# First attention: the three value projections take turns with the score maxima

**Trace summary.** How to read it: one execution, slowest core, us unless ns; L and a number is a source line. 1 busy time by engine, 2 the same in 40 slices (tenths; PEclk the granted TensorE clock), 3 DMA queues, 4 the chain that set the end, 5 groups by cost and what they waited for, 6 DMA issues and landing times. The chain is left out here.

```text
span 2527.7 us, 36695 instructions
## 1 busy us (share of the span) xinstructions
PE 2232.6 (88%) x13376; PEld 1396.6 (55%) x13376; DVE 1576.7 (62%) x3383; ACT 1105.8 (44%) x2321; POOL 395.8 (16%) x463
## 2 busy tenths in 40 slices
PE   5989889888899984997888888888888799999999
PEld 2545445544445543774555655665665466666665
DVE  6364555555555543555465566566655599999997
ACT  4555555444455551333333343334333344444444
POOL 0011111110100000002212223112110122222222
PEclk7988888888888887998798898999998799999999
DMA  4000100010000000111000000000000111111111
GB/s 140 10 24 16 25 21 23 19 53 19 21 21 19 16 16 27 55 52 41 16 11 13 22 23 25 14 11 10 17 14 7 62 59 49 52 56 61 62 62 37
DMA packets 63014, 82.31 MB, mean 33 GB/s; under 512 B 12446, under 2 KB 57174, under 8 KB 60406
## 3 DMA queue, kind: packets, MB, share of 16 engines
q1 hardware_dynamic: 54836, 63.59, 8.6%
q0 software_dynamic: 5168, 14.51, 1.8%
q10 hardware_dynamic: 2834, 1.88, 0.3%
HBM read 50.16 MB, written 13.83 MB: 25 GB/s over the span
## 5 line engine op out<-in xcount | busy, mean ns | idle before, releaser
L1904 ACT ACTIVATE s_arena<-bank,s_m_b 128x371 f32<-128x371 f32 x512 | 254.7, 571 | 266.8 <-PE bank L1856 266.8
L1930 DVE TENSOR_TENSOR s_arena<-s_arena 128x742 f16<-128x742 f32 x256 | 282.7, 1104 | 8.8
L794 PE MATMUL bank<-s_arena,s_V 128*128 128x371 f32 (+1 forms) x768 | 265.7, 481 | 13.8 <-ACT s_arena L920 13.8
L794 PEld LDWEIGHTS bank<-s_arena,s_V 128*128 128x128 f32 (+1 forms) x768 | 140.0, 191 | 97.9 <-issue 29.1
L996 DVE TENSOR_REDUCE s_Mx<-bank 128x2 f32<-128x742 f32 x192 | 172.1, 925 | 25.6 <-PE bank L762 23.6
L1928 DVE CAST s_arena<-s_arena 128x742 f16<-128x742 f32 x256 | 143.2, 559 | 47.7 <-ACT s_arena L1904 47.7
L1854 PE MATMUL bank<-s_arena,s_up_hi 128*128 128x371 f16 x512 | 165.3, 323 | 6.8 <-DMA s_arena<-yT_lo_all 6.8
L1957 POOL TENSOR_TENSOR s_arena<-s_arena 128x371 f32<-128x371 f32 x112 | 113.7, 1015 | 348.7 <-DVE s_arena L1939 348.7
L1855 PE MATMUL bank<-s_arena,s_up_hi 128*128 128x371 f16 x512 | 165.1, 323 | 0.0
L1856 PE MATMUL bank<-s_arena,s_up_lo 128*128 128x371 f16 x512 | 165.1, 323 | 0.0
L762 PE MATMUL bank<-s_arena 64*128 64x371 f16 x384 | 124.4, 426 | 45.4 <-DVE s_Mx L996 42.1
(11 more groups left out here) (300 smaller groups left out, 4762.7 us busy)
## 6 DMA issues: line engine op xcount, KB each, us to landing
s_arena<-gateT_all SPq DMA_DIRECT2D x16, 1484.0 KB, 6.6
s_arena<-s_arena SPq DMA_DIRECT2D x160, 96.0 KB, 2.1
s_down<-in_m_W POOLq DMA_DIRECT2D x3, 2048.0 KB, 8.0
s_arena<-sorted_x SPq DMA_DIRECT2D x54, 64.0 KB, 1.8
sorted_y<-s_arena SPq DMA_DIRECT2D x54, 64.0 KB, 1.5
s_rows_in<-in_x SPq DMA_DIRECT2D x14, 187.5 KB, 2.4
s_h0T<-s_arena SPq DMA_DIRECT2D x128, 1.5 KB
s_Wo<-in_m_W POOLq DMA_DIRECT2D x8, 256.0 KB, 3.1
```

The costliest lines, as they stand in the source:

```text
L794: n = mm(bank[:, z.b + 3, 0:T], z.V[0:ROWS[k], k, hd // 2, D0 * (hd % 2):D0 * (hd % 2) + 2 * D0], z.P[0:ROWS[k], hd % 2, k, :], start=k == ...
L1904: nc.scalar.activation(d.hid[:, c, :], hid_bank(n, c), ACT.Gelu_apprx_tanh, bias=res["m1_b1"][:, e, c:c + 1]).then_inc(s["gelu_done"], 1)
L1930: v.tensor_tensor(d.hid_lo[:, some, :], d.hid[:, some, :], d.hid_hi[:, some, :], ALU.subtract)\
```

**Old kernel.**

| | before |
|---|---|
| time, median of 3 (lowest to highest) | 2525.73 us (2525.12 to 2527.98) |
| the profiled execution: time, span | 2529.46 us, 2527.7 us |
| mean granted TensorE clock | 0.895 of full speed |
| PE busy | 2232.6 us, 88% of the span |
| DVE busy | 1576.7 us, 62% |
| ACT busy | 1105.8 us, 44% |
| POOL busy | 395.8 us, 16% |
| one value tile's copy out of PSUM on ACT (L889) | 597 ns |

**Task.**

```python
q, k, v = (proj(Wq), proj(Wk), proj(Wv))          # h normalized, 128 -> 8 heads x 64
dots = jnp.einsum('bhqd,bhkd->bhqk', q, k) * scale
attn = jax.nn.softmax(dots, axis=-1)
out = jnp.einsum('bhqk,bhkd->bhqd', attn, v)
out = out.transpose(0, 2, 1, 3).reshape(b, n, INNER)
out = jnp.einsum('bne,ce->bnc', out, Wo)
return out + x
```

**Change tried.** The three value tiles leave `qkv` and enter `maxima`. That stage now has 15 turns in place of 12, on the same two pairs of banks in alternation; turns 1, 6 and 11 are value tiles (one bank of the pair is used), the others are pairs of score tiles. A turn waits until what stood in its pair two turns earlier was read: by ScalarE's copy for a value tile (`v_ready`), by VectorE's reduction for maxima (`max_done`). The wait for all three value tiles in front of the first maxima is gone. `WORK` follows, and so the planned order of both slots on all engines is made anew.

```diff
@@ -150,11 +150,27 @@
 
 
 TURN = ((1,), (("PE", .9), ("ACT", .5)))
+
+
+TURNS = 5 * NT
+
+
+def value_tile(j):
+    return j % 5 == 1
+
+
+def maximum(j):
+
+    t, k = divmod(j, 5)
+    return 4 * t + (k - 1 if k else 0)
+
+
 WORK = {
     "tdnn": [((1,), (("PE", 3.1), ("ACT", .5))), ((1,), (("SP", .05), ("PE", .9), ("ACT", .5)))],
     "norm0": [((1,), (("DVE", 2.2), ("POOL", .6), ("DVE", 1.1))), TURN, ((1,), (("DVE", 1.1),))],
-    "qkv": ring(H0, 4, (("PE", .48), ("ACT", .97), ("SP", .05), ("DVE", 1.1))) + [((4,), (("PE", .65), ("ACT", .6)))] * NT,
-    "maxima": [((1, 4), (("PE", .33), ("DVE", .92)))] + ring(H0 * NT // 2, 2, (("PE", .33), ("DVE", .92)), start=1)
+    "qkv": ring(H0, 4, (("PE", .48), ("ACT", .97), ("SP", .05), ("DVE", 1.1))),
+    "maxima": [((1, 2), (("PE", .33), ("DVE", .92)))]
+    + [((2,), (("PE", .65), ("ACT", .6)) if value_tile(j) else (("PE", .33), ("DVE", .92))) for j in range(1, TURNS)]
     + [((1, 2), (("PE", .5), ("ACT", 2.7)))],
     "heads": attention0(),
     "out0": [((8,), (("DVE", 1.3),)), ((1, 6), (("PE", .8), ("DVE", .6))), ((2, 7), (("PE", .8), ("DVE", .6))),
@@ -742,26 +758,26 @@
                         mm3(bank[:, z.b + i % 4, 0:TP], weights("Wk" if i % 2 else "Wq", np.s_[:, tile(i // 2)]), x)\
                             .then_inc(s["qk_psum"], 1)
                         yield
-                    for t in range(NT):
-                        pe.wait_ge(s["qk_hi"], z.at("qk_hi", 2 * t + 10))
-                        pe.wait_ge(s["qk_lo"], z.at("qk_lo", 2 * t + 10))
-                        mm3(bank[:, z.b + t, :], (x[0][:, tile(t)], x[1][:, tile(t)]), weights("Wv", np.s_[:, :]))\
-                            .then_inc(s["v_psum"], 1)
-                        yield
 
                 def maxima(z):
                     s = z.s
+                    x = z.hT_hi, z.hT_lo
                     pe.wait_ge(s["qk_hi"], z.at("qk_hi", 2 * H0))
                     pe.wait_ge(s["qk_lo"], z.at("qk_lo", 2 * H0))
-                    pe.wait_ge(s["v_ready"], z.at("v_ready", NT))
-                    for i in range(H0 * NT // 2):
-                        if i >= 2:
-                            pe.wait_ge(s["max_done"], z.at("max_done", i - 1))
-                        for a in range(2):
-                            hd, t = divmod(2 * i + a, NT)
-                            n = mm(bank[:, z.b + 2 * (i % 2) + a, 0:T], z.QS[0:D0, hd, tile(t)], z.KS[0:D0, hd, 0:T],
-                                   start=True, stop=True)
-                        n.then_inc(s["smax_psum"], 1)
+                    for j in range(TURNS):
+                        b = z.b + 2 * (j % 2)
+                        if j >= 2 and value_tile(j - 2):
+                            pe.wait_ge(s["v_ready"], z.at("v_ready", j // 5 + 1))
+                        elif j >= 2:
+                            pe.wait_ge(s["max_done"], z.at("max_done", maximum(j - 2) + 1))
+                        if value_tile(j):
+                            t = j // 5
+                            mm3(bank[:, b, :], (x[0][:, tile(t)], x[1][:, tile(t)]), weights("Wv", np.s_[:, :])).then_inc(s["v_psum"], 1)
+                        else:
+                            for a in range(2):
+                                hd, t = divmod(2 * maximum(j) + a, NT)
+                                n = mm(bank[:, b + a, 0:T], z.QS[0:D0, hd, tile(t)], z.KS[0:D0, hd, 0:T], start=True, stop=True)
+                            n.then_inc(s["smax_psum"], 1)
                         yield
                     pe.wait_ge(s["max_done"], z.at("max_done", H0 * NT // 2))
                     for t in range(NT):
@@ -884,14 +900,15 @@
                             fn((z.KS if i % 2 else z.QS)[0:D0, 2 * (i // 2) + a, :],
                                bank[D0 * a:D0 * a + D0, z.b + i % 4, 0:TP], ACT.Copy).then_inc(z.s["qk_hi"], 1)
                         yield
+
+                def maxima(z):
                     for t in range(NT):
+                        b = z.b + 2 * ((5 * t + 1) % 2)
                         act.wait_ge(z.s["v_psum"], z.at("v_psum", t + 1))
                         fn(z.V[:, t, :, :].rearrange("p c (b d) -> p c b d", b=3)[:, :, 0::2, :],
-                           bank[:, z.b + t, :].rearrange("p (c b d) -> p c b d", c=PAIRS, b=2), ACT.Copy)\
+                           bank[:, b, :].rearrange("p (c b d) -> p c b d", c=PAIRS, b=2), ACT.Copy)\
                             .then_inc(z.s["v_ready"], 1)
                         yield
-
-                def maxima(z):
                     act.wait_ge(z.s["maxT_psum"], z.at("maxT_psum", 1))
                     fn(z.QB[D0:D0 + H0 + 1, :, :],
                        bank[0:H0 + 1, z.b, 0:TP].unsqueeze(1).to_broadcast([H0 + 1, H0, TP]),
@@ -990,9 +1007,12 @@
                         yield
 
                 def maxima(z):
-                    for i in range(H0 * NT // 2):
+                    for j in range(TURNS):
+                        if value_tile(j):
+                            continue
+                        i = maximum(j)
                         dve.wait_ge(z.s["smax_psum"], z.at("smax_psum", i + 1))
-                        b = z.b + 2 * (i % 2)
+                        b = z.b + 2 * (j % 2)
                         v.tensor_reduce(z.Mx[:, 2 * i:2 * i + 2], bank[:, b:b + 2, 0:T], AX, ALU.max)\
                             .then_inc(z.s["max_done"], 1)
                         yield

```

**Predicted.** After the projections the kernel was taken as bound by VectorE, not TensorE. Up to 3.0 us gained less 1.4 and 0.7 left 0.9 us per sequence, 14 us over some 15 sequences: 2512 us, range 2494 to 2538.

**Outcome.** New time over old: 1.0046, so close to no change.

The changed kernel takes 2535.27 us (median of 7 runs, 2526.20 to 2537.53); in the same runs the kernel before takes 2525.73 (2515.66 to 2532.09). The medians lie 9.5 us apart. The ratio, taken over all runs and not from the two medians alone, is 1.0046, 95% interval 1.0026 to 1.0066: slower by a little, where 14 us less was forecast.

The account below looks back on a forecast made before the run.

Parts of the forecast that it names:

- VectorE stands idle for 2.98 us meanwhile: Before the first maxima, during value matmuls and the other slot's output projection: first reductions fill VectorE's idle time, up to 3.0 us gained per sequence.
- Three waits of about 0.95 us while a value tile holds a pair, half of them filled: In the maxima: VectorE waits for score matmuls and hand-over, 2.9 us per sequence; other slot's norm and routing leave 1.4.
- 0.7 us for value matmuls at half clock: In the maxima: value matmuls take about twice their 1.96 us and delay the scores behind them, costing 0.7 us per sequence.
- Net 0.9 us per sequence, 14 us over some 15 sequences: Whole kernel: the gain left per sequence after both costs, added up over the sequences to reach 2512 us.
- The other side: Maxima: unfilled waits of about 1.5 us, 4.5 lost against 3.0 gained per sequence, 2548 us; slower by over 0.2%: chance 0.30.
- a new order can shift which stages meet: Both slots' planned order: a caveat with no size given, not readable from the rows, for which the range was made wide.

**Why the prediction was wrong.**

**The outcome and its cause.** The changed kernel took 2535.27 us against 2525.73 (medians; ratio 1.0046, 1.0026 to 1.0066), where 2512 was forecast. Two things make this up. The gain of 0.9 us that was forecast for each sequence isn't there: the later sequences take 58.03 us each before and after. And a loss is made in the first four of sixteen sequences. With these four as before and the other twelve changed the ratio is 1.0002 (0.9976 to 1.0029); with these four changed and the others as before it is 1.0038 (1.0012 to 1.0064). In the traces the first phase ends at 985.80 us before and at 993.01 after, 7.2 us later. The same code stands behind it and took between 1530.5 and 1544.1 us in ten traces, so one trace each can't account for the 9.5 us in full.

**What happens in the start.** The two slots aren't in step there. The first sequence runs its maxima nearly alone, and TensorE does its heads while the second sequence's maxima are fed in between. The new order delays both. The copy on ScalarE that closes the first sequence's maxima comes 3.3 us later (63.32 for 59.98), the second's 4.6 more. The second's turns get one place for each head that TensorE does of the first, a step of 3.45 us, and value turns use up such steps. The order alone would do some of this: `plan`, the simulation in the kernel from its assumed durations, which knows no clock levels, has the second closing copy 3.4 us later with the changed `WORK` and the fourth 7.7 us later, and it gains them back only with 1.0 us in each later sequence (61.6 us for 62.6), which the chip doesn't give. The new order also shifts the work against TensorE's clock. Windows of the kernel before (us, busy time of PE, PEld, DVE, ACT, POOL, granted clock, DMA):

```profile
48.00:64.00 16.00, 13.29 (x37) 3.08 (x37) 14.85 (x21) 6.39 (x10) 0.00 (x0) 0.51 0.11 26
64.00:72.00 8.00, 8.00 (x39) 4.42 (x37) 3.48 (x6) 6.68 (x16) 0.00 (x0) 1.00 0.11 25
```

and of the changed kernel:

```profile
48.00:64.00 16.00, 13.19 (x46) 3.44 (x45) 13.93 (x20) 6.67 (x13) 0.00 (x0) 0.71 0.17 38
64.00:72.00 8.00, 7.11 (x22) 2.77 (x21) 3.88 (x7) 4.90 (x7) 0.00 (x0) 0.50 0.00 0
```

Before, the half clock (1.2 GHz) falls on the first sequence's maxima, where VectorE is busy 14.85 of 16 us and sets the pace; at 64 us the clock is back and TensorE does 39 matmuls in 8 us. After, the half clock comes in one piece from 55.9 to 73.0 us (windows of 1 us; before, from 46.7 to 63.8) and reaches on into the heads, where TensorE is busy 7.11 of 8 us, and it does 22. The first six matmuls of the heads start 0.31 us apart there, and 0.16 before. Eight microseconds at half clock are worth some 4 us at full clock, an estimate from these rows. Over the 60 us from 60 to 120 the granted clock is 0.94 before and 0.81 after. In ten traces this mean goes with the delay: the three whose last closing copy comes at 933.61 us or later have 0.79 to 0.83, the others, at 929.92 or earlier, 0.89 or more. One program traced twice, with only the first sequence as before, is on both sides: 933.61 and 928.19 us, with 0.79 and 0.89. So a difference of 5.4 us can arise with no difference in order. The Trainium skill says that the window in which activity is watched for this clock runs freely and isn't reset when a kernel starts ("TensorE: Matmul & The Clock Gate", What's actually happening); the two traces of one program agree with that, since the clock came back at 64.8 us in the one and at 62.8 in the other. How much of the loss is the clock's and how much the order's was not separated: the traces show the late copies and the low clock together and not which causes which, and the planned dummy matmuls changed with the order too (45 before and 33 after, from 600 to 985 us).

**The lost head steps don't suffice.** With the second sequence alone changed its closing copy is 5.85 us late (107.09 against 101.24), the next one 0.5 us, and the kernel isn't slower (0.9981, 0.9962 to 0.9999). With the first sequence put back to the old arrangement the loss is gone from the time (0.9982, 0.9955 to 1.0010), and with the second put back as well (1.0001, 0.9977 to 1.0026). So in the median it takes both, though one of the two traced executions with the first put back came out late. By which of the later steps the delay of 8 us at the second sequence becomes 13.6 at the fourth and then 7.75 for good was not isolated.

**"VectorE stands idle for 2.98 us meanwhile", worth up to 3.0 us per sequence.** Right in kind, too large. One reduction moves in front of the other slot's output projection, and the idle time falls to 1.27 us: 1.7 us gained.

**Three waits of about 0.95 us while a value tile holds a pair, half of them filled; 0.7 us for value matmuls at half clock.** Forecast were 1.4 and 0.7 us, 2.1 together; some 0.9 was measured. In the later sequences the reductions wait 2.0 us for score matmuls in five sequences, 0.4 us each; just one of the value tiles comes at half clock, and a reduction of the routing waits 0.56 us behind it. Both sides of the sum were too large by about as much, so it is by luck that the stage's total was near: 0.74 us shorter (21.55 to 20.81), against 0.9 forecast.

**"Net 0.9 us per sequence, 14 us over some 15 sequences".** This is the step that failed. The stage's gain was added up over the sequences as if what follows kept its length. The convolution behind it took 0.74 us more per sequence (its fifty matmuls in five sequences 29.5 us in place of 25.8), since the half-clock stretch of 17.1 us now ends 5.0 us behind the closing copy in place of 3.7. Gain and loss cancel: 58.04 and 58.02 us per sequence. This is no accident of the two kernels. With one of three matmuls left out of each value tile, 0.64 us of TensorE work less in every sequence, the late sequences took 58.02 us, and the same fifty matmuls of the convolution 29.1 us; with one more in each tile they took 58.04 us, and the fifty 22.7 us. So a saving of 0.64 us comes back as 0.66 us in the convolution, and a cost of 0.64 us as 0.62 us less there. The round of the later sequences is tied to TensorE's swing between the two clocks, and savings of this size are not paid out. Larger ones were not tried.

**The other side.** The forecast's way to a loss was 1.5 us in each sequence from unfilled waits, 2548 us. No such cost exists: twelve changed sequences would have lost 18 us by it, a ratio of 1.007, and with twelve of sixteen changed, and the first four not, the ratio is 1.0002 (0.9976 to 1.0029). The measured time lies inside the stated range, 2494 to 2538 us, but no term of the sum put it there. The forecast did warn that a new order can shift which stages meet, and widened the range for it; it read only rows of the later sequences, and the start, where this happened, was not among them.

**What to carry to other kernels.**

Mark one instruction per round and take its distances in both traces before explaining a difference: here they showed at once that the steady rounds cost the same and that the first four lose. When TensorE's clock swings with the rounds of a loop, don't multiply a small saving in one stage by the number of rounds; look at what runs at half clock behind it, and put a small known cost in and take it out to see whether the round moves at all. When an order is planned for all rounds, look at the first ones by themselves: a turn more can cost a whole step of the other stream there.

**What was not expected of the hardware.**

- The last two closing copies stood 58.01 to 58.04 us apart in all ten traces (eight of the experiments, before and after), whether a sequence had 0.64 us more or 0.64 us less of matmuls or another order of its maxima. That two streams lock to the swing of TensorE's clock was not expected.
- One program, traced twice, differs by 5.4 us after some 930 us (933.61 and 928.19), with a granted clock of 0.79 and 0.89 from 60 to 120 us. A single trace of a start doesn't tell an order's own cost to better than that.
- A low clock costs by its place and not only by its length: the half-clock stretch at the first sequence is 17.1 us long in both kernels. Before, it lies from 46.7 to 63.8 us, beside a VectorE that sets the pace; after, from 55.9 to 73.0 us, seven of its 17 us in the heads.
